# A two-layer graph kernel: later places for VectorE's and ScalarE's shares, denominators of four steps at once, seven buffers

**Profiler page.** The page is one execution under the profiler, slowest core; times in us unless marked ns, Lnnn a source line. Parts: engine busy times, 40 slices in busy tenths (PEclk is TensorE's granted clock), DMA queues, the critical chain, the costliest instruction groups (busy, mean ns, idle before and its releaser), DMA issues.

```text
span 381.6 us, 5734 instructions
## 1 busy us (share of the span) xinstructions
PE 348.8 (91%) x2377; PEld 127.6 (33%) x2377; DVE 271.9 (71%) x334; ACT 206.8 (54%) x266; POOL 75.7 (20%) x118
## 2 busy tenths in 40 slices
PE   1598897899878999998998999999999999999996
PEld 1355331123311232332322433332333333335564
DVE  2834949998689898779789776797987977522211
ACT  1120745977567779735767857257668656512100
POOL 5471583222122012022020300000008200001200
PEclk9968899999999999999999999999999999999999
DMA  6999999999999995056029000000000000000011
GB/s 181 182 106 108 108 108 107 107 108 109 106 107 108 106 107 54 2 55 57 0 15 96 3 0 2 0 2 1 2 0 2 0 2 0 2 0 2 2 55 57
DMA packets 10409, 20.67 MB, mean 54 GB/s; under 512 B 1232, under 2 KB 1296, under 8 KB 10128
## 3 DMA queue, kind: packets, MB, share of 16 engines
q0 software_dynamic: 9216, 16.78, 44.3%
q1 hardware_dynamic: 1168, 3.52, 2.5%
HBM read 69.58 MB, written 1.05 MB: 185 GB/s over the span
## 4 chain that ended last, share of the span: by engine, by line
PE 51%; DVE 11%; ACT 4%; issue 3%
PE pb L1223 17%; PE pb L1135 10%; PE pb L1244 9%; PE pa L1135 8%; DVE yp L916 5%; ACT yp L684 2%; DVE coded L828 2%; PE pa L1035 1%; PE pa L1109 1%; PE pa L1103 1%; DVE gmax L797 1%; DVE um L804 1%; PE pa L1099 1%; PE pa L1012 1%; ACT vx L576 1%
## 5 line engine op out<-in xcount | busy, mean ns | idle before, releaser
L684 ACT ACTIVATE yp<-yp,tbias,delta 128x1024 f32<-128x1024 f32 (+1 forms) x160 | 163.6, 1066 | 78.0 <-DVE yp L916 77.9
L916 DVE SCALAR_TENSOR_TENSOR yp<-s8b,t8neg,coded 128x1024 f32<-128x1024 f32 (+1 forms) x160 | 165.7, 1081 | 24.4 <-PE pb L1244 23.2
L1223 PE MATMUL pb<-yp,enta 128*64 128x512 f32 x512 | 136.4, 616 | 15.3 <-ACT yp L684 15.2
L1244 PE MATMUL pb<-yp,onesf 128*32 128x512 f32 x512 | 68.2, 605 | 0.0
L1135 PE MATMUL pb<-am,h 128*64 128x512 fp8e4 x480 | 61.7, 379 | 0.0
L451 POOL DMA_DIRECT2D am<-adj_t x64 | 34.7, 551 | 110.5 <-DMA am<-adj_t 63.2
L1223 PEld LDWEIGHTS pb<-yp,enta 128*64 128x64 f32 x512 | 28.6, 136 | 80.4 <-ACT yp L684 49.0
L1135 PEld LDWEIGHTS pb<-am,h 128*64 128x64 bf16 x480 | 29.1, 110 | 45.1 <-issue 33.5
L828 DVE TENSOR_TENSOR coded<-am,vx 128x2048 uint16<-128x2048 uint16 x32 | 38.9, 1217 | 1.1 <-ACT vx L576 1.1
L513 POOL TENSOR_SCALAR rstd<-rstd 128x8 f32<-128x8 f32 x4 | 3.7, 931 | 157.6 <-ACT rstd L617 157.6
L1135 PE MATMUL pa<-am,h 128*64 128x512 fp8e4 x288 | 34.8, 380 | 0.0
(11 more groups left out here) (165 smaller groups left out, 222.1 us busy)
## 6 DMA issues: line engine op xcount, KB each, us to landing
am<-adj_t POOLq DMA_DIRECT2D x64, 256.0 KB, 26.6
enta<-ent SPq DMA_DIRECT2D x1, 1040.0 KB, 5.1
xs<-xt SPq DMA_DIRECT2D x1, 1024.0 KB, 11.6
out<-yp SPq DMA_DIRECT2D x4, 256.0 KB, 2.0
mats<-eye SPq DMA_DIRECT2D x1, 320.0 KB, 7.1
num<-w_t SPq DMA_DIRECT2D x1, 32.0 KB, 2.0
a_sb<-a_cols SPq DMA_DIRECT2D x1, 0.5 KB, 2.0
```

The source lines that it names most:

```text
L684: e = sc.activation(y, y, ACT.Exp, bias=tbias[:, at:at + 1], scale=delta[:, 0:1])
L916: y = v.scalar_tensor_tensor(out=yp[:, n % YS, r * HALF:r * HALF + W], in0=s8b[:, pair(b) % 2, cols(b)], scalar=t8neg[:, at:at + 1], in1=c ...
L1223: t.matmul(acc2(b)[s * D:(s + 1) * D, :], enta[:, at, 0:D], yp[:, n % YS, s * HALF:(s + 1) * HALF], start=(jt == 0), stop=final, tile_posi ...
L1244: mm = t.matmul(dens[at:at + 32, :], onesf[:, 0:32], yp[:, (n - 1 + r) % YS, s * HALF:(s + 1) * HALF], start=(jt == 1), stop=final, tile_p ...
```

**Timings so far.**

| | before |
|---|---|
| median of 3 runs | 382.31 us (382.23 to 383.61) |
| the profiled execution's own time | 383.43 us |
| its span in the profile | 381.6 us |
| TensorE (PE) busy | 348.8 us, 91% of the span |
| VectorE (DVE) busy | 271.9 us, 71% |
| ScalarE (ACT) busy | 206.8 us, 54% |
| GpSimd (POOL) busy | 75.7 us, 20% |

**Computes.**

```python
h = relu(layernorm(x))
scores = (h @ W @ a[:64])[:, None] + (ent @ W @ a[64:])[None, :]
e = where(scores > 0, scores, 0.2 * scores)
e = where(adj > 0, e, -9e15)
x = x + elu(softmax(e, axis=1) @ ent + h)
h = relu(layernorm(x))
return x + (adj == 1) @ h + h
```

**Change tried.** The denominators of steps 32 and later are multiplied four steps at a time, with seven buffers `yp` for five; the second buffer of `coded` and one slot of the mask store go. The steps of `biggest` stand in a table; VectorE's and ScalarE's shares of a block's change, of the finishes and of two of the first norms get later step numbers, in part later than the TensorE work that uses them. `lone_rows` moves from the block's change to its fourth step on VectorE.

```diff
 HALVES = (1, 1, 2, 2, 2)
 CHUNK = 2048
 UNIT = 2 * CHUNK
-SLOTS = 28
-YS = 5
+SLOTS = 27
+YS = 7
+FOUR_FROM = 32
 KC = 32
...
          (0, 2), (0, 3), (3, 4), (3, 5), (1, 2), (1, 3),
          (0, 4), (0, 5), (1, 4), (1, 5), (2, 4), (2, 5),
          (0, 6), (0, 7), (1, 6), (1, 7), (2, 6), (2, 7), (3, 6), (3, 7))
-PIECE_AT = (49, 53, 59, 63, 70, 74, 79, 83, 88, 92, 96, 100, 104, 108, 112, 116, 120, 124)
+PIECE_AT = (50, 51, 64, 67, 72, 78, 83, 84, 89, 93, 97, 100, 104, 108, 112, 116, 120, 124)
 PIECES = len(PIECE_AT)
 VISITS = (1, 3, 7)
 OPENS = (0, 2, 4, 8, 12, 16, 22)
-PART_AT = (75, 91, 123)
+PART_AT = (77, 91, 123)
 UNDER_WAY = 11
...
     def landed_of(q):
         return slot_of[q // 2] * 2 + q % 2, 16 * (1 + (q // 2 >= SLOTS))
-    def landed_at(q):
-        return min(24, max(0, int(q * 1.27 - 14.2))) if q < 32 else 2 * (q - 24) + 7
-    def sum_at(b, k):
-        n = landed_at(chunk0[b] + (k + 1) * HALVES[b] - 1) + (b >= 3)
-        return max(n, read_at(b - 1) + 2) if b >= 2 else n
-    def read_at(b):
-        return sum_at(b, NQ - 1) + 1
-    SROWS = [None, 2, 16, 14]
-    TURN = [read_at(b + 1) - start_of[b] + 1 for b in range(NB - 1)]
-    LARGEST = [t + 2 for t in TURN]
-    SHIFTS = LARGEST
-    VROWS = [t + 1 for t in SHIFTS]
-    FIN = [dict(den=1, comb=2, back=3, inv=4, bc=5, t=6, e=6, c=8, xc=9, sq=9, var=10, vs=11, hi=14, r=15, mid=15,
-                lo=17)] + [
-           dict(den=1, comb=None, back=None, inv=2, bc=3, t=4, e=4, c=6, xc=7, sq=7, var=8, vs=9, hi=12, r=13, mid=13,
-                lo=15)] * (NP - 2)
-    LONE_AT = 12
-    NORM = {2: dict(dev=1, h=4), 3: dict(dev=3, h=6)}
+    SUMS = [None, (0, 0, 0, 0, 1, 0, 3, 4), (7, 9, 12, 14, 15, 18, 20, 22), (30, 30, 32, 38, 40, 42, 48, 52),
+            (58, 62, 67, 68, 76, 78, 80, 84)]
+    READ = [None] + [s[-1] + 3 for s in SUMS[1:]]
+    TURN = [None] + [s[-1] + 2 for s in SUMS[1:]]
+    LARGEST = [None] + [t + 3 for t in TURN[1:]]
+    VROWS = [None] + [t + 2 for t in TURN[1:]]
+    VOUT = [None] + [t + 2 for t in VROWS[1:]]
+    SROWS = [None, 2, 20, 14]
+    FIN = [dict(den=2, comb=2, back=3, inv=5, bc=5, t=7, e=7, c=9, xc=8, sq=9, var=9, vs=10, hi=13, r=15, mid=15, lo=18)] + [
+           dict(den=2, comb=None, back=None, inv=5, bc=4, t=8, e=7, c=8, xc=8, sq=8, var=9, vs=10, hi=13, r=14, mid=14, lo=14)] * (NP - 2)
+    LONE, LONE_AT = 3, 13
+    NORM = {2: dict(dev=3, h=8), 3: dict(dev=5, h=10)}
     COLS_AT = (13, 20, 22)
...
             return ctx.enter_context(nc.semaphore(name))
         am = sb("am", [P, SLOTS, UNIT], FP8)
-        coded = sb("coded", [P, 2, UNIT], U8)
+        coded = sb("coded", [P, UNIT], U8)
         yp = sb("yp", [P, YS, 2 * HALF], F32)
         s8b = sb("s8b", [P, 2, 2 * HALF], F32)
         vx = sb("vx", [P, 2, 2 * HALF], U8)
...
                     at = jt * m + r
                     e = sc.activation(y, y, ACT.Exp, bias=tbias[:, at:at + 1], scale=delta[:, 0:1])
                 e.then_inc(exp_done, 1)
-                if n == COLS_AT[-1] + 1:
+                if n == COLS_AT[-1] + 3:
                     s_cols(range(1, NP))
                 if b >= 1 and jt == 1:
                     sums_out(b - 1)
...
                     if b >= 1 and jt == SROWS[b] + 1:
                         s_rows(b)
                     for h in range(first[b + 1], first[b + 2]):
-                        if jt == VROWS[b] + 1:
+                        if n == VOUT[b + 1]:
                             v_rows(b + 1, h)
             sums_out(NB - 1)
             negatives(NP - 1)
...
                 if u == 0:
                     dve.wait_ge(vx_ready, first[b + 1])
                 t = 2 * tiles(b)
-                v.tensor_tensor(coded[:, U % 2].bitcast(U16).rearrange("p (t i) -> p t i", t=t),
+                if U:
+                    dve.wait_ge(y_made, steps_of(U))
+                v.tensor_tensor(coded[:].bitcast(U16).rearrange("p (t i) -> p t i", t=t),
                                 am[:, slot_of[U]].bitcast(U16).rearrange("p (t i) -> p t i", t=t),
                                 vx[:, pair(b) % 2, cols(b)].bitcast(U16).unsqueeze(1).to_broadcast(
                                     [P, t, width(b) // 2]), ALU.add).then_inc(coded_ready, 1)
...
             largest(0, 0)
             shifts(0)
             put_codes(0, 0)
-            lone_rows(0)
             for n in range(STEPS_ALL):
                 b, jt = block_at(n)
                 W = width(b)
...
                     at = jt * m + r
                     e = jt % SUB * 2 * HALF + r * HALF
                     y = v.scalar_tensor_tensor(out=yp[:, n % YS, r * HALF:r * HALF + W], in0=s8b[:, pair(b) % 2, cols(b)],
-                                               scalar=t8neg[:, at:at + 1], in1=coded[:, unit_at(b, c // 2) % 2, e:e + W].bitcast(I8),
+                                               scalar=t8neg[:, at:at + 1], in1=coded[:, e:e + W].bitcast(I8),
                                                op0=ALU.max, op1=ALU.add)
                 y.then_inc(y_made, 1)
                 if jt % SUB == SUB - 1 and c + 1 < HALVES[b] * NQ:
                     put_codes(b, c // 2 + 1)
+                if jt == LONE:
+                    lone_rows(b)
                 if b >= 2:
                     f = FIN[b - 2]
                     if jt == f["inv"]:
...
                     if n == f["h"]:
                         normed(p)
                 if b + 1 < NB:
-                    if n == read_at(b + 1):
+                    if n == READ[b + 1]:
                         read_sums(b + 1)
                     for h in range(first[b + 1], first[b + 2]):
-                        if jt == LARGEST[b]:
+                        if n == LARGEST[b + 1]:
                             largest(b + 1, h)
-                    if jt == SHIFTS[b]:
+                    if n == LARGEST[b + 1]:
                         shifts(b + 1)
                     if n + 1 == start_of[b + 1]:
-                        lone_rows(b + 1)
                         put_codes(b + 1, 0)
             inverses(NP - 1)
             weighted(NP - 1)
...
                 b, jt = block_at(n)
                 for b2 in range(1, NB):
                     for k in range(3 if b2 == 1 else 0, NQ):
-                        if sum_at(b2, k) == n:
+                        if SUMS[b2][k] == n:
                             biggest(b2, k)
                 if b >= 2:
                     f = FIN[b - 2]
...
                     if b >= 1 and jt == SROWS[b]:
                         s_rows(b)
                     for h in range(first[b + 1], first[b + 2]):
-                        if jt == TURN[b]:
+                        if n == TURN[b + 1]:
                             turn(b + 1, h)
-                        if jt == VROWS[b]:
+                        if n == VROWS[b + 1]:
                             v_rows(b + 1, h)
                 pe.wait_ge(exp_done, n + 1)
                 if jt == 0 and b >= 2:
...
                 for v, at in enumerate(PIECE_AT):
                     if at <= n < at + SUB:
                         neighbours(v, n - at)
-                if jt % 2 == 1:
-                    if jt == 1:
+                batch = 4 if n >= FOUR_FROM else 2
+                if jt % batch == batch - 1:
+                    opens = jt == batch - 1
+                    if opens:
                         if b >= 1:
                             pe.wait_ge(den_sb, 2 * b)
                         else:
                             pe.wait_ge(h0_ready, 2)
-                    for r in range(2):
-                        for s in range(2):
-                            at = r * D + s * 32
-                            mm = t.matmul(dens[at:at + 32, :], onesf[:, 0:32],
-                                          yp[:, (n - 1 + r) % YS, s * HALF:(s + 1) * HALF],
-                                          start=(jt == 1), stop=final, tile_position=(0, at))
-                    mm.then_inc(pv_done, 2)
+                    for m in range(n - batch + 1, n + 1, 2):
+                        for r in range(2):
+                            for s in range(2):
+                                at = r * D + s * 32
+                                mm = t.matmul(dens[at:at + 32, :], onesf[:, 0:32],
+                                              yp[:, (m + r) % YS, s * HALF:(s + 1) * HALF],
+                                              start=(opens and m + batch == n + 1), stop=(final and m + 1 == n),
+                                              tile_position=(0, at))
+                        mm.then_inc(pv_done, 2)
                 if jt == LONE_AT:
                     lone_rows(b)
```

**Forecast.** TensorE was taken to bound the kernel from about step 48 on, alternating with VectorE earlier. From 382.3 us, 5.5 for fewer changes and 5 for fewer waits gave 372 us, 8 in 10 between 366 and 379.5.

**Outcome.** New time over old: 0.9536, so faster.

The kernel after takes 364.82 us (median of 4 runs, 364.37 to 365.55) against 382.38 us before (382.23 to 383.61): a ratio of 0.9536, 95% interval 0.9509 to 0.9562, or 17.6 us less. The profiled execution took 364.49 us, its span is 362.7 us.

A forecast was written before the change was run, and what follows sets the result against it.

The forecast's parts named there:

- Batches of four: Blocks 2 to 4: dropping 24 of 48 changes between products and denominators at 0.28 us saves 6.7 us, perhaps 5.5 effective.
- the share for gaps: Of the 6.7 us from fewer changes, perhaps 5.5 falls where TensorE has no gap; the rest was not counted.
- The waits for exponentials: At block changes VectorE loses its lead, so TensorE waits 15.2 us; later places and seven buffers together regain about 5 us.
- the share of these waits that would come back: Most of about 4 us after 160 us, only a third of the remaining 11 before, where VectorE's work fills the time.
- Buffers: Seven buffers, taken together with later places, let VectorE keep its lead at block changes; together about 5 us.
- The other side: At three block changes TensorE stops in its order, some 4 us each, ending near 387 us; slower overall given 0.07.
- One buffer of codes: VectorE drains before each code, costing under 0.1 us each, off the path where TensorE bounds.

**Why the prediction was right in direction and wrong in size.**

The prediction was 372 us with 366 to 379.5 us as its range, and the kernel takes 364.8 us. The direction was right, the size was not: 17.6 us were gained where 10.5 (5.5 and 5) were forecast. The main cause of the outcome is that VectorE may now run several steps ahead of TensorE: its reading of a block's sums stands three steps behind the step in which TensorE ends them, where it stood one step behind. With that reading put one step behind again, and the taking of the largest one step earlier, the kernel took 375.7 us and VectorE's wait for the sums rose from 4.8 to 21.1 us; with the finishes and norms alone at their old places it took 370.0 us.

**Batches of four: right mechanism and size, the size partly by luck.** The forecast was 5.5 us: 24 changes fewer at 0.28 us, which are the 0.15 us that a product takes longer behind denominators (1.01 for 0.86 us) and an estimated 0.13 us for the change into denominators, make 6.7 us, less a share for steps in which TensorE has gaps anyway. With batches of two throughout and all else as after the kernel took 369.9 us, so the batches give 5.1 us; with old places they give 5.4 us (383.95 to 378.6). A batch of four took 1.85 us, which is 2 x 0.86 + 0.13. The products use halves of the array and the denominators quarters. The Trainium skill, "TensorEngine Tiling (Array Packing)", section Key Properties, says that changing the tiling mode, and not just the tile, drains TensorE; the rows are in line with that, with 0.15 us on the way back to halves and none measurable between products and the second layer's products, which both use halves (0.86 us). But the share for gaps was not what cut the 6.7 us: from step 32 on TensorE is idle for 0.6 us in the kernel after and for 0.4 us with batches of two. In these two traces 11 of 24 batches of four and 25 of 48 batches of two are followed at once by a product, so 14 of the dearer products went and not 24: 24 x 0.13 + 14 x 0.15 = 5.2 us. Behind the other batches stands other work, such as block sums (L1029), which use quarters too and leave the next product as dear as before:

```profile
212.33 1.85 PE pb L1240 x16
214.18 0.43 PE pa L1029 x8
214.62 1.01 PE pb L1217 x4
```

**The waits for exponentials: right mechanism, mis-sized.** The prediction read TensorE's 15.2 us of such waits as VectorE losing its lead at the changes of blocks, and the runs show that: with VectorE's reading put one step behind the sums they were 7.3 us, with the finishes and norms at their old places 3.7, in the kernel after 1.1. But it gave the places and buffers together 5 us, and they are worth 12.7 us: with batches of two throughout and all else as after the kernel took 369.9 us, and the kernel before, measured beside it, 382.6 us. The step that failed is the share of these waits that would come back: of the 11 us before 160 us of the span only a third, since VectorE's own work was said to fill much of that time. (By its own terms, most of the 4 us behind 160 us and a third of 11, the sum is also nearer 6 to 7 us than the 5 that it used.) The step rested on one window, 100 to 120 us, where VectorE is busy for 18.34 of 20 us and TensorE for 15.11. The one before it shows VectorE busy for 14.42 us and TensorE full:

```profile
80.00:100.00 20.00, 20.00 (x138) 6.13 (x136) 14.42 (x19) 15.34 (x24) 4.27 (x9) 1.00 1.06 107
```

TensorE and VectorE had taken turns at waiting for each other: first TensorE is full while VectorE stands still, 3.4 us of it for the sums of one block alone, then TensorE starves while VectorE makes up the work. In the kernel after, VectorE works 18.45 and 19.52 us in these two windows:

```profile
80.00:100.00 20.00, 19.01 (x130) 6.39 (x126) 18.45 (x29) 16.20 (x25) 4.22 (x8) 1.00 1.06 107
100.00:120.00 20.00, 18.91 (x124) 4.94 (x126) 19.52 (x24) 16.57 (x21) 4.22 (x8) 1.00 1.06 107
```

Steps 0 to 31, which the batches of four don't touch, took 74.1 us before and 66.4 us after: 7.7 us, where the prediction expected some 4 from all that lies before 160 us.

A second part of the gain is no wait at all. With later places, seven buffers and batches of two the steps took 277.8 us for 293.0; TensorE's idle time in them fell by 11.4 us (13.9 to 2.5), and the other 3.8 us are busy time. (The set-up took 1.8 us longer.) Products are busy for 133.4 us there and for 136.4 before, though nothing of their own was changed: in the chain of waits a product behind a wait takes 1.08 us, behind denominators 1.01 and behind a second-layer product 0.86 us. The 18 waits fewer (20 to 2) would be worth 1.3 to 4.0 us by these lengths, so the 3.0 us fit, but no run shows it apart. The prediction had no term for that.

**Buffers: not a gain by themselves.** The prediction named places and buffers in one breath. With old places seven buffers, paid for with the second buffer of codes and one slot, give nothing (383.95 against 382.6 us): VectorE's wait for buffers falls from 23.2 to 3.6 us, but it then stands still at the sums, 20.7 us instead of 12.9. With later places and five buffers the kernel took 375.4 us, and VectorE waited 25.6 us for buffers and 2.1 us for the sums; with seven 369.9 us. So the later places bring 7.2 us by themselves, and the buffers 5.5 us, but only with them: VectorE's lead is the smaller of two limits. The lead can be read from the traces: from the start of VectorE's instruction of step 32 to that of TensorE's product of it pass 2.6 us before, which is VectorE's 1.28 and ScalarE's 1.15 us and little more; after, 5.5 us.

**What the change table does in detail.** For blocks 2 to 4 VectorE's reading keeps its step number (25, 55, 87); TensorE's last sums moved from steps 24, 54 and 86 to 22, 52 and 84. "Later than TensorE's" is true of the distance, not of VectorE's numbers there. That TensorE's earlier sums alone are not the cause is shown by the run in which VectorE's reading was moved earlier with them, to one step behind (375.7 us). What counts is the distance.

**The other side.** The prediction feared that TensorE, whose `turn` of the sums now stands a step before VectorE's reading of them, would stop in its own order for some 4 us at each of three changes, and end near 387 us (by its own terms, 12 us more and 5.5 us less, 389). No wait of TensorE for that reading shows in the kernel after. At the next such place, where its `v_rows` stands a step before VectorE's `largest`, it waits 2.3 us for shifts instead of 0.9 in all. With VectorE's reading one step behind the sums, where it has less lead, the same wait is 4.3 us, though `largest` then stands no later than `v_rows`.

**One buffer of codes.** The prediction put VectorE's drain before each code, that is its wait until the exponents that read the buffer are made, at under 0.1 us. With two buffers a code began 1.20 us after the last exponents did (161.38 and 162.58 us), with one 1.32 us (150.13 and 151.45 us), so 0.12 us each. What the second buffer and the slot are worth in time was not measured apart: the kernel with old places and seven buffers, which has neither, is 0.31% slower than before (0.02 to 0.60%), and a gain by the buffers may be hidden in that sum.

**What to carry to other kernels.**

When engines walk one list of steps in their own orders, the engine that should be ahead is held back by two limits, the free buffers and the distance between a result of the follower and its own use of it. Here more buffers alone gained nothing, later places alone 7.2 us and both 12.7 us, so try them together. Look at the waits of the engine that isn't the bottleneck: a wait that moves from buffers to results, as some 20 us did here, says which limit comes next. And read more than one window of a stretch in which two engines alternate, since the mean of neighbouring windows, not the fullest one, says what is left to fill.

**What the runs showed of the hardware that was not expected.**

A tiny VectorE instruction took five times as long as usual while GpSimd added a diagonal. In the kernel before, on VectorE (timeline):

```profile
173.30 0.29 DVE L811 TENSOR_SCALAR vq<-um,lim 128x8 f32<-128x8 f32 x1
...
174.03 1.55 DVE L815 TENSOR_SCALAR vq<-vq,lim 128x8 f32<-128x8 f32 x1
```

And on GpSimd:

```profile
174.42 1.12 POOL L522 TENSOR_TENSOR am<-am,eyeb 128x512 fp8e4<-128x512 fp8e4 x1
```

The same kind of instruction on 128x8 numbers took 0.29 and 1.55 us, and the long one ended at 175.58, 0.04 us after GpSimd's at 175.54. With VectorE's reading of the sums one step behind, the same instruction ran beside two such additions and took 2.52 us, from 167.56 to 170.08, GpSimd's second ending at 170.04. In the kernel after it took 0.29 us, and the additions (161.18 to 164.44) fell beside two exponents, 3.32 us where two others took 2.47, and a code, 2.01 us for 1.22. That one engine blocks the other is an inference from the times; no run took the diagonal additions away. One thing doesn't fit: both times the tiny instruction began 0.3 to 0.4 us before the first addition is shown to begin, so it should have been done by then; GpSimd's times in the profile are rough. The Trainium skill, "GPSIMD Engine Reference", section Specifications, says that GpSimd's way into SBUF is shared with VectorE, with contention for some of VectorE's instructions; these cases are in line with it, but no run shows whether these instructions are among them.
